# New order of TensorE's work in the delta-rule solve, and the rescaling of pending sums on VectorE instead of GpSimd

### What does this kernel compute?

```python
def step(St, inp):                       # 256 tokens, one after the other
    kt, qt, vt, at, bt = inp
    Sk = jnp.einsum('bhij,bhj->bhi', St, kt)
    err = Sk - vt
    Sn = at[..., None] * St - (bt[..., None] * err)[..., None] * kt[:, :, None, :]
    ot = jnp.einsum('bhij,bhj->bhi', Sn, qt)
    return (Sn, ot)
S0 = jnp.zeros((Bb, H, DV, DQK), x.dtype)   # 4 sequences, 16 heads, 128 x 128
_, outs = jax.lax.scan(step, S0, (tfirst(k), tfirst(q), tfirst(v), tfirst(a), beta.transpose(1, 0, 2)))
...
x = _layernorm(x + _L0_attn_ref(x, ...), axis=-1)
x = _layernorm(x + _L0_xattn_ref(ctx_1024, x, ...), axis=-1)
x = _layernorm(x + _L0_ffn_ref(x, ...), axis=-1)
```

### What does the change do?

In PE's loop the sums for the queries of block n are no longer computed in iteration n behind the outputs of block n-1, but in iteration n+1, behind the merge grams and ahead of the turn of the first half. The grams of the next block's keys and of the block itself move from ahead of that turn to behind the outputs. ACT's copy `nearest` moves likewise. The last block's query sums come after the loop. The rescale of the pending sums goes from POOL, where it began an iteration, to DVE, where it stands between the weighing of outputs and the second half of the solve. POOL's own order is otherwise as it was.

```diff
--- before.py
+++ after.py
@@ -511,14 +511,16 @@
             if n + 1 < N8:
                 for j in AHEAD[n]:
                     gram(GRAM[("merge", j)])
-                gram(GRAM[("keys", n + 1)])
-                gram(GRAM[("block", n + 1)])
+            if n:
+                queries(n - 1)
             s = STEP[(8 * n + 4, 4, 0)]
             turn(s)
             merge(s)
             if n:
                 out(n - 1)
-            queries(n)
+            if n + 1 < N8:
+                gram(GRAM[("keys", n + 1)])
+                gram(GRAM[("block", n + 1)])
             if n + 1 < N8:
                 mid = 8 * (n + 1)
                 m = lowbit(mid)
@@ -538,6 +540,7 @@
                     assert WITHIN[n] == [None] * ng
                     for i in range(ng):
                         merge(s0 + i)
+        queries(N8 - 1)
         out(N8 - 1)
         wait("merged", len(STEPS))
         wait("o_ready", N8)
@@ -713,11 +716,11 @@
         for n in range(N8):
             if n + 1 < N8:
                 grams_out(AHEAD[n])
-                nearest(n + 1)
             turn_out(STEP[(8 * n + 4, 4, 0)])
             if n:
                 outputs(n - 1)
             if n + 1 < N8:
+                nearest(n + 1)
                 mid = 8 * (n + 1)
                 m = lowbit(mid)
                 ng = groups(m)
@@ -931,10 +934,20 @@
                 dst, src = dst[:, :, 4:], src[:, :, 4:]
             signal = q["first_merged"] if first else q["merged"]
             if mid in RESCALED:
-                wait("rescaled", RESCALED[mid])
+                dve.wait_ge(q["rescaled"], upto("rescaled", r) + RESCALED[mid])
                 dve.tensor_tensor(dst, dst, src, ALU.add).then_inc(signal, 1)
             else:
                 dve.tensor_copy(dst, src).then_inc(signal, 1)
+
+        def rescale(mid):
+
+            m = lowbit(mid)
+            par = mid - m
+            if par:
+                wait("merged", last_step(par) + 1)
+            t = free(tot[m][:, par // m:par // m + 1, :], 0, [[0, 2], [0, m], [1, NB]])
+            reg = RP[:, :, mid:mid + m, :]
+            dve.tensor_tensor(reg, reg, t, ALU.mult).then_inc(q["rescaled"], 1)
 
         weigh_keys(0)
         mask_block(0)
@@ -956,9 +969,11 @@
             if n:
                 shift_outputs(n - 1)
                 weigh_outputs(n - 1)
+            mid = 8 * (n + 1)
+            if mid in RESCALED:
+                rescale(mid)
             wait("v4_ready", n + 1)
             solve4(n, 1)
-            mid = 8 * (n + 1)
             if mid < CH or ch == 0:
                 step(to_end(V[:, mid - 4:mid, :], n, 1))
                 ins = dve.tensor_tensor(V[:, mid - 8:mid - 4, :], V4[:, :, :],
@@ -1129,18 +1144,6 @@
             w = flat(W[:, 8 * n + 4:8 * n + 8, :])
             pool.tensor_tensor(w, w, PO[:, 0, :], ALU.add).then_inc(q["pold_ready"], 1)
 
-        RESCALE = rescaled_mids(ch)
-
-        def rescale(mid):
-
-            m = lowbit(mid)
-            par = mid - m
-            if par:
-                wait("merged", last_step(par) + 1)
-            reg = RP[:, :, mid:mid + m, :].rearrange("p k s b -> p k (s b)").rearrange("p k (s b) -> p k s b", b=NB)
-            t = free(tot[m][:, par // m:par // m + 1, :], 0, [[0, 2], [0, m], [1, NB]])
-            pool.tensor_tensor(reg, reg, t, ALU.mult).then_inc(q["rescaled"], 1)
-
         def mask_merges(js):
 
             for j in js:
@@ -1161,9 +1164,6 @@
         key_products(1)
         decays(1)
         for n in range(N8):
-            mid = 8 * (n + 1)
-            if mid in RESCALE:
-                rescale(mid)
             if n + 1 < N8:
                 mask_merges(AHEAD[n])
             if ch or n:
```

### Where does the old version spend its time?

One profiled execution on the slowest core, in us unless ns is written; L12 is line 12 of the kernel. 1 busy time (PEld: TensorE's weight loads), 2 busy tenths in 40 slices (PEclk: granted clock), 3 DMA queues, 4 the chain that ended last, 5 costly groups with the idle time before them and its releaser, 6 DMA issues. The chain is left out here.

```text
span 2247.5 us, 19259 instructions
## 1 busy us (share of the span) xinstructions
PE 1541.1 (69%) x4770; PEld 915.6 (41%) x4774; DVE 1484.6 (66%) x2921; ACT 759.5 (34%) x1832; POOL 911.1 (41%) x1297
## 2 busy tenths in 40 slices
PE   6657877877667877686678777767677776614435
PEld 2235555542344545352455555423455552400013
DVE  4777677427567777357766773374777763499987
ACT  4532322245322322445223223453223224342223
POOL 1455454003265464014644550042645550019932
PEclk9878978889789888897789888888888788755556
DMA  3000000011000000011000000110000000200000
GB/s 113 31 17 0 1 1 1 1 39 55 19 1 0 1 1 1 19 51 44 0 1 1 1 1 19 36 40 19 1 0 1 1 1 1 70 0 0 0 1 19
DMA packets 11579, 34.04 MB, mean 15 GB/s; under 512 B 1865, under 2 KB 5329, under 8 KB 10449
## 3 DMA queue, kind: packets, MB, share of 16 engines
q1 hardware_dynamic: 11472, 32.84, 4.4%
HBM read 31.78 MB, written 1.05 MB: 15 GB/s over the span
## 5 line engine op out<-in xcount | busy, mean ns | idle before, releaser
L812 DVE SCALAR_TENSOR_TENSOR V<-V,vec 128x512 f32<-128x512 f32 x288 | 269.1, 948 | 103.7 <-ACT V L647 92.0
L382 PE MATMUL psum<-xT,wall 128*128 128x512 f32 x512 | 261.4, 657 | 71.7 <-ACT V L647 48.5
L423 PE MATMUL psum<-KQ,K 128*128 128x256 f32 x640 | 296.7, 582 | 5.4 <-ACT scr L674 4.7
L482 PE MATMUL psum<-scr,VT 128*128 128x128 f32 (+3 forms) x768 | 195.5, 367 | 84.4 <-issue 38.0
L935 DVE TENSOR_TENSOR RP<-RP,psum 128x128 f32<-128x128 f32 (+3 forms) x312 | 114.9, 404 | 178.4 <-PE psum L482 176.4
L423 PEld LDWEIGHTS psum<-KQ,K 128*128 128x128 f32 x640 | 164.1, 285 | 84.7 <-ACT scr L674 32.4
L382 PEld LDWEIGHTS psum<-xT,wall 128*128 128x128 f32 x512 | 102.3, 208 | 217.0 <-issue 104.5
L482 PEld LDWEIGHTS psum<-scr,VT 128*128 128x128 f32 x768 | 122.6, 210 | 143.0 <-issue 93.7
L448 PE MATMUL psum<-cst,V 128*128 128x128 f32 x320 | 89.4, 311 | 123.8 <-DVE V L894 85.9
L1490 POOL TENSOR_TENSOR m_y<-m_y,m_hC 128x1024 f32 x32 | 129.5, 4046 | 99.3 <-DVE m_hC L1467 98.6
L685 ACT COPY VT<-psum 128x128 f32<-128x128 f32 x320 | 79.1, 270 | 268.2 <-PE psum L448 267.3
(11 more groups left out here) (227 smaller groups left out, 3210.0 us busy)
## 6 DMA issues: line engine op xcount, KB each, us to landing
wall<-in_wall SPq DMA_DIRECT2D x32, 512.0 KB, 3.7
wall<-in_wg SPq DMA_DIRECT2D x4, 1024.0 KB, 4.7
wall<-in_wo SPq DMA_DIRECT2D x4, 1024.0 KB, 4.7
x<-in_x SPq DMA_DIRECT2D x1, 1024.0 KB, 5.8
V<-in_xT SPq DMA_DIRECT2D x1, 1024.0 KB, 7.3
f_w<-in_w1T SPq DMA_DIRECT2D x1, 1024.0 KB, 5.6
f_w<-in_w2T SPq DMA_DIRECT2D x1, 1024.0 KB, 7.7
f_w<-in_w3T SPq DMA_DIRECT2D x1, 1024.0 KB, 10.2
```

The source lines that it names most:

```text
L382: mm = pe.matmul(PJ[j % 4][:, :], wall[:, hl % HALF, mat, kt, :], xc[:, kt, :], start=(kt == 0), stop=(kt == KT - 1))
L423: pe.matmul(out, kk, qq, start=True, stop=True).then_inc(q["gram_done"], 1)
L482: pe.matmul(out, VT[:, s % RV, :], rhs, start=True, stop=True, skip_group_check=True)\
L812: ins = dve.scalar_tensor_tensor(out=cv[i % 2], in0=raw[i % 2][:, B * k:B * k + CW], scalar=vec[:, g, hl, TAPS * mat + k:TAPS * mat + k + ...
```

### What were the times without the change?

| What | Value |
|---|---|
| median of 3 runs | 2254.79 us (2253.18 to 2256.41) |
| the profiled execution | 2249.31 us, its span 2247.5 us |
| PE, DVE, ACT, POOL busy | 69%, 66%, 34%, 41% of the span |
| POOL, rescales (L1142), 52 of them | 119.8 us busy |
| DVE, additions of merges (L935) | 114.9 us busy, 178.4 us idle ahead of them |
| POOL, first of the query products (L1109) | 48.3 us busy, 241.5 us idle ahead of them, all for PE's sums (L430) |
| in 700 to 800 us of the span, within a solve | PE 76.92, DVE 73.46, ACT 25.19, POOL 51.43 us busy |

### What was expected?

It took each eight-row block of the solve as a chain through four engines, closed by VectorE, 73% busy there. Terms: 2255 + 210 (late pending sums) - 70 (rescale) - 30 (TensorE) = 2365 us, range 2290 to 2430.

### Did it help?

New time over old: 1.0852, so slower.

| | before | after |
|---|---|---|
| median of 4 runs | 2254.53 us | 2447.38 us (2441.14 to 2451.2) |
| ratio | 1 | 1.0852, 95% interval 1.0828 to 1.0876 |
| profiled execution, its span | 2249.31, 2247.5 us | 2447.51, 2445.7 us |
| granted clock, mean of the span | 0.809 | 0.770 |

A forecast was written before the change was run, and what follows sets the result against it.

The forecast's parts named there:

- what TensorE gives back: On TensorE, query sums (1.24 us) leave the stretch before the next turn, grams enter; early outputs return perhaps 30 us.
- The late pending sums: On GpSimd, late query sums delay pending sums for VectorE: 4.2 us in one block, 3.3 average, 210 us over 64.
- The rescale: GpSimd's rescales (119.8 us) and VectorE's operations hinder each other; moved to VectorE at about half that time, some 70 us return.
- a gap: On VectorE, the moved rescales were to fall into idle time, taking about half of GpSimd's 119.8 us.
- The way to the other side: VectorE's rescales and freed GpSimd shorten blocks, late pending sums cost under 1 us each: 2225 us; faster had chance 0.12.

### Why the direction was right and the size wrong

**The main cause.** PE's sums for the queries of a block came one iteration later, and GpSimd, which runs its program in order, stood at them before the decays, the masks and the pending sums that VectorE needs for the second half of each block. With GpSimd's query products moved behind its pending sums, and nothing of TensorE's order changed, the kernel took 2208.26 us in place of 2447.38, and VectorE's wait for the pending sums fell from 279.1 to 3.9 us. With the query sums alone put back on TensorE it took 2224.09 us.

**The three terms of the forecast.** Measured one after the other, they are:

| Step | forecast | measured | from |
|---|---|---|---|
| rescale from GpSimd to VectorE | -70 us | -62 us | 2254.08 to 2191.97 |
| TensorE's order without the late queries: grams behind the outputs | -30 us | +32 us | 2191.97 to 2224.09 |
| query sums one iteration later | +210 us | +223 us | 2224.09 to 2447.38 |
| sum | +110 us | +193 us | 2254.08 to 2447.38 |

The last two terms depend on the order in which they are taken. With the late queries in place and GpSimd's query products moved behind its pending sums, TensorE's new order cost 16 us beside the rescale alone (2208.26 against 2191.97), and the late query sums in GpSimd's program the other 239 us (2447.38 against 2208.26).

**The step that failed: what TensorE gives back.** The forecast said that outputs done early in the longer blocks would return perhaps 30 us, and counted the query sums that leave the stretch ahead of the next turn, and the grams that enter it, as TensorE's work alone. Measured it was a loss: 32 us with the query sums in their old place, 16 us with them late and GpSimd's order made to fit. This wrong sign makes 62 or 46 of the 83 us by which the forecast was short; the rest lies in the late query sums (13 or 29 us) and in the rescale (8 us). VectorE's waits for merges did get shorter beside the kernel with the rescale alone, by 60.0 us in the first of these two kernels and 60.9 us in the second (the additions of merges and the merge inside a block together). What the sum left out is that VectorE waits for the results of the moved work as well:

- The grams of the keys are copied by ScalarE and weighed by VectorE right behind the values of the block. With the rescale and the grams moved, VectorE waited 117.4 us for them, against 13.8 us with the rescale alone.
- With the query sums late too and GpSimd's query products behind its pending sums, VectorE waited 56.6 us for the query sums and 37.4 us for the key sums, against 7.5 and 13.8 us.

**Where the loss lies in the changed kernel.** The wait for the key sums is not it: 14.1 us, 14.6 us before. Beside the kernel with the rescale alone, the span is 255.7 us longer. VectorE's idle time ahead of the sum with the pending sums grew by 270.3 us, that for the query sums by 81.1 us and that for the additions of merges by 12.2 us; its idle time for the merge inside a block fell by 39.3 us and its busy time by 73.6 us (1458.3 to 1384.7), which together is 250.7 us. In one block the turn of new values did follow 0.80 us after them, before 3.05 us. But TensorE had stood 7.50 us until then, and its granted clock was 0.50 (1.2 GHz) in that step, 1.00 (2.4 GHz) before; the way from the turn to the first addition of merges took 3.36 us, before 2.37. How much of the 193 us the lower clock makes was not measured by itself. Over the span the clock fell from 0.809 to 0.770, and VectorE's idle time ahead of the additions of merges is 33.9 us longer in the changed kernel (153.4 us) than with GpSimd's query products moved back (119.5 us, clock 0.813), where TensorE's order is the same.

**The late pending sums.** The forecast added up GpSimd's work from the query sums to the pending sums as 6.92 us in one block of the kernel before and put the start at the end of the query sums. In the same block after, it took 7.13 us, and VectorE waited 5.00 us where 4.2 us of lateness was forecast. The average, 3.3 us a block, was a guess below this; 223 us over 64 blocks is 3.5 us a block net, 239 us would be 3.7. The bare wait is 4.5 us in each of 62 blocks (279.1 us); against it stand the 73.6 us of busy time and the 39.3 us of waiting for the merge inside a block that VectorE has less of than with the rescale alone.

**The rescale.** The forecast said that GpSimd's rescales and VectorE's operations hold each other up, and that about 70 us come back. With the rescale moved alone the kernel gained 62 us: VectorE's two groups of products and sums in the solve fell from 152.8 and 139.0 us to 115.2 and 101.8 us, against 68.2 us of rescales of its own. The 70 us were not added up from rows, so that they came near is in part luck. A product of 64 elements had taken 4.45 us beside a rescale of 4.55 us. The Trainium skill, page "SBUF — State Buffer", section "Who interferes with whom", says that a VectorE instruction with two inputs in SBUF contends with a GpSimd instruction that reads SBUF, and that the order of issue decides which of the two is held up. This trace agrees: the product started 0.19 us after the rescale and took 4.45 us, where most products of that size at that line took 0.22 to 0.23 us. (The 0.29 us for 128 elements that the forecast set beside it is that of an addition at another line; the reading stands without it.) The forecast also held that the rescale would fall into a gap. With TensorE's new order and the rescale on GpSimd the kernel took 2513.53 us; moving the rescale to VectorE then gained 66 us, hardly more than the 62 us without that gap. What it gained there was the shorter chain on GpSimd (VectorE's wait fell from 395.3 to 279.1 us), while VectorE's own busy time rose from 1319.6 to 1384.7 us.

**The way to the other side.** It was put at 2225 us, should the late pending sums cost under 1 us each. They cost more, so it did not happen. Once GpSimd's query products stood behind its pending sums, the new order of TensorE with the rescale on VectorE did give 2208.26 us, faster than the kernel before by 1.7 to 2.2%, though still slower than the rescale alone.

### What carries over to other kernels?

When a producer is moved later in one engine's program, follow it through every in-order program that waits for it, and list what stands behind that wait: here products needed only a block later stood ahead of sums needed at once, and moving one call on the consumer repaired 239 us. A change of two parts should be priced, and timed, by its parts: here one part was worth 62 us and was buried under a loss of 255 us. When work is put behind other work on an engine that seems to have room, ask who waits for its result, not only what it leaves.

### What did the runs show of the hardware that was not expected?

- Contention goes both ways. In the changed kernel VectorE's largest rescale (4096 elements, 4.70 us) ran beside GpSimd's query products, and these took 5.46 us; in the block told of above three such products took 1.74 us beside a rescale of 512 elements, before 1.28 to 1.30 us in most blocks. The group of these products rose from 87.0 us (mean 481 ns) to 124.8 us (mean 676 ns), on the very chain that VectorE was waiting for:

```profile
827.92 5.46 POOL L1127 TENSOR_TENSOR scr<-K,KQ 128x192 f32<-128x192 f32 x3
828.10 4.70 DVE L950 TENSOR_TENSOR RP<-RP,tot 128x4096 f32<-128x4096 f32 x1
```

- VectorE did the rescale of 4096 elements in 4.70 us and those of 512 in 0.68 to 1.21 us; GpSimd needed up to 8.9 us and 1.3 to 1.5 us.
- The low clock moved from one part of TensorE's work to another. In the block told of above the changed kernel's turns and merges, after 7.50 us without work, were granted 0.50; in the kernel before they had 1.00, and the outputs and query sums ahead of them 0.56. Over the whole kernel the merges (L482) rose from a mean of 367 to 472 ns, while the products of the outputs (L500) fell from 374 to 301 ns, and TensorE's busy time stayed nearly the same (1541.1 and 1533.8 us). VectorE waits for the merges. The kernel before first:

```profile
L482 PE MATMUL psum<-scr,VT 128*128 128x128 f32 (+3 forms) x768 | 195.5, 367 | 84.4 <-issue 38.0 <-DVE RP L935 24.3 <-ACT VT L685 18.2
...
L500 PE MATMUL psum<-scr,centre 128*128 128x192 f32 (+2 forms) x384 | 83.3, 374 | 0.0
```

```profile
L482 PE MATMUL psum<-scr,VT 128*128 128x128 f32 (+3 forms) x768 | 262.5, 472 | 59.3 <-issue 32.7 <-DVE RP L938 10.8 <-ACT VT L688 5.6
...
L500 PE MATMUL psum<-scr,centre 128*128 128x192 f32 (+2 forms) x384 | 61.7, 301 | 0.0
```
